# Cross-attention and quantised FFN: the k and v products of ctx as plain fp32 instead of heads and tails

**Profile.** The page is one execution under the profiler, slowest core; times in us unless marked ns, Lnnn a source line. Parts: engine busy times, 40 slices in busy tenths (PEclk is TensorE's granted clock), DMA queues, the critical chain, the costliest instruction groups (busy, mean ns, idle before and its releaser), DMA issues.

```text
span 210.0 us, 4848 instructions
## 1 busy us (share of the span) xinstructions
PE 194.8 (93%) x1673; PEld 136.9 (65%) x1677; DVE 157.1 (75%) x355; ACT 131.4 (63%) x288; POOL 122.6 (58%) x166
## 2 busy tenths in 40 slices
PE   7999799889899999999999999999999998998692
PEld 2556466666477778678867877887775665554451
DVE  1367296997657977889788978888889998525674
ACT  2347220676686879687868786877776696693201
POOL 3722129988506896599559865986674053254441
PEclk9999999999999999999999999999999999999799
DMA  5934525407605720582075207521442001001011
GB/s 163 322 89 132 146 75 151 127 5 219 182 5 142 205 61 1 152 226 82 3 216 162 76 9 226 148 77 29 131 124 75 5 3 51 2 2 53 0 50 50
DMA packets 23639, 20.89 MB, mean 99 GB/s; under 512 B 3648, under 2 KB 23616, under 8 KB 23616
## 3 DMA queue, kind: packets, MB, share of 16 engines
q1 hardware_dynamic: 23616, 20.59, 34.3%
HBM read 5.77 MB, written 2.10 MB: 37 GB/s over the span
## 4 chain that ended last, share of the span: by engine, by line
PE 78%; DVE 9%; issue 4%; SPq 2%; ACT 2%; POOL 2%; DMA 1%; POOLq 0%; ACTq 0%
PE ps_m L927 21%; PE ps_m L1025 14%; PE ps_t L1011 14%; PE ps_s L996 13%; PE ps_t L909 7%; PE ps_m L1043 3%; PE ps_m L1035 3%; DVE negmax L736 3%; SPq L337 2%; DMA qst<-qp 1%; PE ps_m L1004 1%; DVE wf_s L798 1%; POOL xbo L466 1%; DVE bv_wide L860 1%; DVE z L769 1%
## 5 line engine op out<-in xcount | busy, mean ns | idle before, releaser
L736 DVE TENSOR_REDUCE negmax<-ps_s 128x2 f32<-128x512 f32 x128 | 84.0, 682 | 23.3 <-PE ps_s L996 22.6
L644 ACT ACTIVATE probs<-ps_t 128x512 f32<-128x512 f32 x128 | 73.6, 597 | 14.9 <-PE ps_t L1011 14.8
L996 PE MATMUL ps_s<-kst,qst 96*128 96x256 bf16 x256 | 48.5, 272 | 1.5 <-DMA qst<-qp 1.4
L1011 PE MATMUL ps_t<-qst,kst 98*128 98x256 bf16 x256 | 49.1, 274 | 0.7 <-ACT probs L644 0.5
L1025 PE MATMUL ps_m<-probs,vx 128*32 128x256 f32 x512 | 34.3, 385 | 0.9 <-DVE attn_bias L847 0.5
L1011 PEld LDWEIGHTS ps_t<-qst,kst 98*128 98x128 bf16 x256 | 21.1, 97 | 19.7 <-ACT probs L644 8.6
L996 PEld LDWEIGHTS ps_s<-kst,qst 96*128 96x128 bf16 x256 | 24.7, 97 | 7.1 <-issue 1.8
L909 PE MATMUL ps_t<-zero 128*128 128x512 bf16 x97 | 26.2, 408 | 1.4 <-POOL zero L383 1.3
L1025 PEld LDWEIGHTS ps_m<-probs,vx 128*32 128x32 f32 x512 | 13.4, 109 | 13.0 <-issue 3.8
L577 ACT ACTIVATE oT<-ps_m 128x256 f32<-128x256 f32 x32 | 12.2, 382 | 15.3 <-PE ps_m L1025 15.3
L429 POOL TENSOR_TENSOR kp<-kf,kp 128x512 bf16<-128x512 f32 x7 | 9.8, 1404 | 17.8 <-DVE kp L723 17.8
(11 more groups left out here) (140 smaller groups left out, 345.9 us busy)
## 6 DMA issues: line engine op xcount, KB each, us to landing
kst<-kp SPq DMA_DIRECT2D x48, 128.0 KB, 2.5
qst<-qp SPq DMA_DIRECT2D x48, 128.0 KB, 2.4
x_s<-in_x SPq DMA_DIRECT2D x8, 256.0 KB, 3.0
ctx_s<-in_ctxT SPq DMA_DIRECT2D x8, 256.0 KB, 3.3
out<-x_s SPq DMA_DIRECT2D x7, 256.0 KB, 2.4
wk_s<-in_wk SPq DMA_DIRECT2D x1, 256.0 KB, 3.4
wq_s<-in_wq SPq DMA_DIRECT2D x1, 256.0 KB, 3.6
wv_s<-in_wv SPq DMA_DIRECT2D x1, 256.0 KB, 3.4
```

Of the source, the lines that this page charges most:

```text
L644: nc.scalar.activation(probs[:, s % RING, :], ps_t[s % 2][:].rearrange("p k q -> p (k q)"), ACT.Exp, scale=SCALE).then_inc(exp_done, 1)
L736: nc.vector.tensor_reduce(negmax[:, h // TURN, h % TURN:h % TURN + 2, s], ps_s[n % S_BANKS][:], axis=AX.X, op=ALU.max, negate=True).then_i ...
L996: last = nc.tensor.matmul(ps_s[n % S_BANKS][:, j, :], qst[b % LIVE][0:CORE, h, s * P:(s + 1) * P], kst[b % LIVE][0:CORE, h, :], start=True ...
L1011: last = nc.tensor.matmul(ps_t[h % 2][:, k, :], kst[b % LIVE][0:STACK, h, k * P:(k + 1) * P], qst[b % LIVE][0:STACK, h, :], start=True, st ...
```

**Timings so far.**

| | before |
|---|---|
| time, median of 3 runs | 211.57 us (211.48 to 211.86) |
| the profiled execution's own time | 213.03 us |
| its span in the profile | 210.0 us |
| TensorE (PE) busy | 194.8 us, 93% |
| VectorE (DVE) busy | 157.1 us, 75% |
| ScalarE (ACT) busy | 131.4 us, 63% |
| GpSimd (POOL) busy | 122.6 us, 58% |
| chain that ended last | PE 78%, DVE 9%, issue 4% |

**Task.**

```python
x = x + xattn(layernorm(x), ctx_1024, ctx_1024, ...)
x = x + ffn(layernorm(x), ternary_weight, bias, act_scale)

def xattn(query, key, value, ...):
    q = split_heads(query @ Wq + bq)
    k = split_heads(key @ Wk + bk)
    v = split_heads(value @ Wv + bv)
    attn = softmax(einsum('bhqd,bhkd->bhqk', q, k) * SCALE)
    x = einsum('bhqk,bhkd->bhqd', attn, v)
    return x.transpose(0, 2, 1, 3).reshape(B, Nq, C) @ Wo + bo

def ffn(x, ...):
    x_int = clip(round(x / scale), -127, 127)
    return einsum('bsi,oi->bso', x_int * scale, ternary_weight - 1.0) + bias
```

**Change tried.**

`CUT` lists the batches whose k, v and y products are made in heads and tails. The lists of k and v become empty: no head, tail or mask of ctx, wk and wv is made any more, and k and v of batches 1 to 7 are plain fp32 products of `ctx_s` with `wk_s` and `wv_s`. The head and tail of wo no longer wait for the head of wv. The load of ctx waits for the k and v products that read its buffer in place of the mask and tail. y stays as it was.

```diff
-CUT = {"k": range(1, 8), "v": range(1, 8), "y": range(0, 7)}
+CUT = {"k": range(0), "v": range(0), "y": range(0, 7)}
...
                     if s == at["wo"] and prep == 1 and CUT["y"]:
-                        weight_parts("o", wo_s, late_in, 80, "v")
+                        weight_parts("o", wo_s, late_in, 80, None)
```

**Effect.** The kernel now needs 1.2% more time.

The changed kernel takes 214.14 us (median of 3 executions, 213.98 to 214.29) against 211.57 us: ratio 1.0118, 95% interval 1.0095 to 1.0141. Timed again later beside the kernel before on one chip it was 214.49 against 211.43 us, ratio 1.0153 (1.0116 to 1.019). It is slower by 2.6 to 3.1 us. The predicted time was 214.2 us.

What follows compares the result with a forecast made beforehand. The prediction took TensorE to set the pace in the steady part and summed 211.57 + 3.6 + 0.2 - 0.5 - 0.7 = 214.2 us, range 212.4 to 215.8 us.

Steps and rivals of the forecast that it cites:

- TensorE is the limit in the steady part: From 102 to 126 us TensorE was busy 23.95 of 24 us, so its queue's change should pass almost whole into the time.
- 0.30 us more for each product: On TensorE, each whole k or v product grows from 1.42 to 1.72 us; 12 products of batches 2 to 7: 3.6 us.
- The products of batches 1 and 2 would cost 0.8 us: Batch 1, in the opening among fillers and waits: 0.2 us in all; batch 2, where TensorE is full: 0.30 us per product.
- 0.5 us back for the probs: Between 54 and 174 us the weight loader waited 5.0 us for ScalarE's probs, mostly hidden; 0.5 us credited.
- 0.7 us back in the opening: VectorE takes turns with TensorE on the opening's path; one cut less and the weights' work may give 0.7 us.
- The strongest way to the other side: ScalarE's late probs hold TensorE back: most of 5.0 us returns, opening 0.7 us shorter still, near 210.3 us; chance of faster 0.11.

Runs made afterwards that it cites:

- the first four experiments: Against the kernel before (212.0 us): plain products, all cuts kept, 215.02; heads-and-tails products, no cuts from batch 3, 211.43; plain from batch 3, 214.82; k alone plain, 211.92 us.

**Why the prediction was right.**

The forecast was 214.2 us, slower by 2.6, with TensorE's longer products as the reason. The change costs 2.57 us in the first timing and 3.06 in the second, and the main cause is the one named: on a TensorE that is busy all the time (23.97 of 24 us), k and v of batches 3 to 7 take longer as plain fp32 products, by 3.20 us in all. Two runs show this number. The steady part is measured between the third and the thirteenth of the 16 instructions with which TensorE transposes the row maxima (about 52 to 153 us); the ten products lie in it. With the plain products put in and all heads and tails still made, it took 104.70 us against 101.50; with the opening left as it was and only batches 3 to 7 plain, it took 104.70 as well. With the heads and tails of those batches left out and the products kept, it took 101.27.

Point by point:

- **TensorE is the limit in the steady part.** Right. Leaving out the cut, head and tail of five batches, with the products kept, shortened it by 0.23 us, and with plain products leaving them out changed 104.70 us to 104.51 in one trace and 104.76 in another.
- **0.30 us more for each product**, read from half a q product (0.86 us) and half a k product (0.71 us). Nearly right: ten products cost 3.20 us, 0.32 each; the five of k alone, 0.30. The page "FP8 and Floating Point Precision" of the Trainium skill, section "TensorE Precision Notes", says that true fp32 takes four passes through the array. With one pass taken for an fp32r matmul, sixteen passes stand against twelve, and by that rule a product of 1.42 us would become 1.89, as an estimate; the trace has 1.73. A single fp32 matmul took 0.432 us there (two records of 0.216) and an fp32r one 0.118, 3.7 times.
- **The products of batches 1 and 2 would cost 0.8 us.** Too much. With everything else of the opening kept and the plain products put in, the stretch from the first to the third transposition (32 to 53 us), with two and a half of these four products, was 0.47 us longer, and the stretch ahead of it, from TensorE's first product on, no longer (24.51 us against 24.67). TensorE waits for VectorE there, and part of its added work fills those waits.
- **0.5 us back for the probs, the exponentials that TensorE's weight loader waited 5.0 us for.** Too much: 0.23 us in the trace of the steady part with the products kept, nothing to be seen with plain ones, and the weight loader's wait stayed, 5.5 us against 5.0. In the kernel before no matmul waited for probs between 54 and 174 us.
- **0.7 us back in the opening, by one cut less on VectorE and less work on weights.** The size was good: from the first to the second transposition the changed kernel took 10.53 us in both of its traces, 0.83 less than with plain products and all cuts kept; in one of them 0.40 us of this was lost again after a wait for a load of x. The mechanism was wrong, and this is the step that failed. VectorE's missing cut did not bring its next work forward: its copy began 7.22 us after the first transposition with the cut and without it. The work on weights gave nothing either: nearly all of it lies between TensorE's first product and the first transposition, and that stretch took 24.66 and 24.73 us in the changed kernel, 24.67 before. With VectorE's cut kept and only GpSimd's tail of ctx left out, 1.09 us came back in the same stretch. In the kernel before, two VectorE operations (a copy and a cast) took 3.06 us together, the copy behind GpSimd's tail of ctx (1.26 us) and a short memset, the cast behind a long memset. Without the tail the memsets start sooner and only one of the two operations is held up: 2.21 us together in the changed kernel. These 0.85 us account for the 0.83.
- **Not in the sum at all** were the start of the first product, which lay between 6.28 and 7.55 us in eight traces and made the changed kernel's first trace 0.57 us early, the wait of 1.32 us for a load of x in that trace and not in the next, and the clock near the end. They are large enough for the 0.5 us by which the two timings of this change differ, though no run shows which of them made it; the steady part took 104.51 to 104.76 us in all five traces with plain k and v there.

That the sum came so near is in part luck. Its charges were 3.0 us for the ten products of the steady part (3.2 measured) and 0.8 for the four others (0.47 at most), its credits 0.5 (0.23 or nothing) and 0.7 (0.83, by another mechanism); the errors cancel. The changed kernel's first trace was 0.57 us early besides, and in the second timing the difference was 3.06 us.

The strongest way to the other side, freed ScalarE time bringing most of 5.0 us back, was put to the test by leaving the helper work out alone, and gave 0.23 us in the steady part.

**What to carry to other kernels.**

Splitting fp32 products by hand into three fp32r ones saved 0.32 us of TensorE for each product of 256x256x256 here, 0.64 us a batch, and cost 2.3 us a batch on three other engines (1.28 on GpSimd, 0.63 on ScalarE and 0.42 on VectorE). With TensorE full and the others not, the split was the better bargain, although it adds more work than it takes away. Price such a trade from starts in a timeline, of the same product in both forms, as durations are longer (1.89 us against 1.73). And before counting a removed wait as gain, look for what the engine waits for next: with k alone made plain, TensorE's wait of 0.80 us for GpSimd's tail of ctx turned into 0.68 us more of waiting for VectorE.

**What the runs showed of the hardware.**

**VectorE copies and casts and GpSimd work hold each other up.** A VectorE copy of 128x256 fp32 from SBUF took 0.28 us where it began ahead of the GpSimd memset, and 1.38 and 1.79 behind GpSimd work; a cast of 128x512 int32 to bf16 took 0.42 or 1.67 in the same way. The GpSimd memset of two rows took 1.80 us, and 1.96 and 1.99 where the copy or the cast had begun first. Not all of VectorE is held up: its reductions of the row maxima took 0.66 to 0.69 us each in the steady part of the kernel before, and two of them, begun at 40.88 us under such a memset in the kernel after, took 1.28 us together. The page "SBUF — State Buffer" of the Trainium skill, section "SBUF: two separate sides", describes an exclusive lock on a port pair that GpSimd shares with VectorE operations in a two-port mode; it is held for a whole instruction, and "the other fully blocks". By that rule an operation that comes second ends after the first has; the traces agree: the copy of 1.79 us ended at 40.19 us, the memset at 40.04. Waiting first did not always mean going next: the copy of 1.38 us began under the tail of ctx, which ended at 39.60, and ended only at 40.21, after the memset that followed the tail (39.54 to 40.06).

**The clock near the end has two outcomes.** In the session of the first four experiments 18 of 19 executions of the kernel before had a mean granted clock between 0.983 and 0.992, most with spans about 210.1 us, and one had 1.000 and 208.2 us. With k alone plain, nine of ten had 0.999 or more, with a median span of 210.1 us. In the profile of the kernel before the clock was below its upper level between 195 and 205 us, soon after TensorE had idled 1.47 us for VectorE; in that of k alone plain it idled the same 1.47 us and the clock stayed up. The ends of these waits, in the kernel before and then with k alone plain:

```profile
196.04 0.40 PE L1178 MATMUL ps_m<-identb,xq 128*128 128x128 bf16 x4 [1.47 <-DVE xq L777]
```

```profile
197.53 0.40 PE L1180 MATMUL ps_m<-identb,xq 128*128 128x128 bf16 x4 [1.47 <-DVE xq L776]
```

What decides is open. In the profile of the changed kernel the clock fell as well, and the last output product took 2.59 us there against 2.70 before and 1.73 at the full clock, so the comparison of the two profiles is fair. The outcome was worth 1.9 us in the kernel before (one execution at the full clock) and 0.3 and 1.0 us in the two timings of the changed one. In the run with k alone plain it hid an effect of 1.5 us, and only the clock shown with each execution told it from an effect of the edit.
